# Expert numbers loaded four at a time, and the routing before the expert loop put in another order

## What was changed

The expert numbers are read with a call that loads several registers at once, on TensorE, ScalarE and VectorE; the later eleven are read at the third block on TensorE and ScalarE. On ScalarE the exponential of the gates comes before the rows of the second norm, with its table loaded ahead. On GpSimd two scatters stand between the third and the fourth power. The prefix sums over the tiles of a half, made by two VectorE additions, are made by more rank products. The context products of a half lie in two neighbouring banks and are reduced in one instruction. On VectorE the first expert numbers come before the comparisons, and the second half's weights between the two sets of comparisons. The diff, cut to its core:

```diff
-XA_BANKS = (4, 6, 5, 7)
+XA_BANK = (6, 4)
...
+        def expert_numbers(engine, lo, hi):
+            _, values = nc.values_load_multi_w_load_instructions(expert_u[0:1, lo:hi], engines=[engine], min_val=0,
+                                                                 max_val=E - 1)
+            return list(values)
...
@@ gpsimd
-            for n in range(4):
-                lo = 4 * (n % 2)
+            def deviation(n):
+                lo = HB * (n % 2)
                 pool.wait_ge(var_ready, n + 1)
...
-            for n in range(2):
-                pool.wait_ge(x2_ready, HB * (n + 1))
+            def sort_rows(n, lo, hi):
+                pool.wait_ge(x2_ready, hi)
                 pool.wait_ge(weight_ready, n + 1)
                 pool.wait_ge(slot_ready, n + 1)
-                for b in range(HB * n, HB * n + HB):
+                for b in range(lo, hi):
                     nc.gpsimd.indirect_dma_start(out=xs_dram.ap(),
...
+            for n in range(3):
+                deviation(n)
+            pool.wait_ge(xs_cleared, 16)
+            pool.wait_ge(number_ready, B)
+            sort_rows(0, 0, HB // 2)
+            deviation(3)
+            sort_rows(0, HB // 2, HB)
+            sort_rows(1, HB, B)
...
@@ tensor
-                    i = mm(bank[7][0:S, E * b:E * b + E], ctxT[:, b, :], gwc, start=True, stop=True)
+                    i = mm(bank[0][0:S, E * b:E * b + E], ctxT[:, b, :], gwc, start=True, stop=True)
...
+            width = (1 + HB) * E
+            def earlier_half():
+                for b in range(HB):
+                    mm(bank[1][:, 0:width], ones_pp[:],
+                       stat("gm0", (HB + b) * E, E).unsqueeze(1).broadcast_to([P, 1 + HB, E]), start=(b == 0), stop=False)
+                pe.wait_ge(carry_ready, 1)
+                mm(bank[1][:, 0:width], ones[:], stat("carry")[0:1, :], start=False, stop=False)
             def ranks(n):
-                out = bank[n][:, 0:(1 + HB) * E]
-                if n == 1:
-                    pe.wait_ge(carry_ready, 1)
-                    mm(out, ones_pp[:], stat("exc0", HB * E, E).unsqueeze(1).broadcast_to([P, 1 + HB, E]),
-                       start=True, stop=False)
-                    mm(out, ones[:], stat("carry")[0:1, :], start=False, stop=False)
                 pe.wait_ge(sel_ready, n + 1)
-                mm(out, before[:], stat(f"gm{n}", E, (1 + HB) * E), start=(n == 0), stop=False)
-                pe.wait_ge(nsel_ready, n + 1)
-                mm(out, ones_pp[:], stat(f"exc{n}"), start=False, stop=True).then_inc(rank_mm, 1)
+                mm(bank[n][:, 0:width], before[:], stat(f"gm{n}", HB * E, width), start=(n == 0), stop=False)
+                for k in range(1, 1 + HB):
+                    i = mm(bank[n][:, 0:width], ones_pp[:], stat(f"gm{n}", (HB - k) * E, width),
+                           start=False, stop=(k == HB))
+                i.then_inc(rank_mm, 1)
...
             context_values(1)
+            earlier_half()
             ranks(1)
...
             pe.wait_ge(expert_ready, 1)
-            experts = [pe.value_load(expert_u[0:1, j:j + 1], min_val=0, max_val=E - 1) for j in range(NS)]
+            experts = expert_numbers(mybir.EngineType.PE, 0, EARLY)
             for s in range(NB + 2):
...
-                if s == 0:
+                if s == 2:
                     pe.wait_ge(expert_ready, 2)
-                if s + NS < NB:
-                    experts.append(pe.value_load(expert_u[0:1, s + NS:s + NS + 1], min_val=0, max_val=E - 1))
+                    experts += expert_numbers(mybir.EngineType.PE, EARLY, NB)
                 if s >= 2:
...
@@ scalar
-            second_norm(0)
-            gate_weights(0)
-            second_norm(1)
-            gate_weights(1)
+            nc.scalar.preload_act_table(ACT.Exp)
+            for n in range(2):
+                act.wait_ge(nmr_ready, n + 1)
+                act.wait_ge(std_ready, 3 + n)
+                gate_weights(n)
+                second_norm(n)
             nc.scalar.preload_act_table(ACT.Gelu)
             act.wait_ge(expert_ready, 1)
-            experts = [act.value_load(expert_u[0:1, j:j + 1], min_val=0, max_val=E - 1) for j in range(NS)]
+            experts = expert_numbers(mybir.EngineType.Activation, 0, EARLY)
...
-            act.wait_ge(expert_ready, 2)
-            experts += [act.value_load(expert_u[0:1, j:j + 1], min_val=0, max_val=E - 1) for j in range(NS, NB)]
             for j in range(NB):
+                if j == 2:
+                    act.wait_ge(expert_ready, 2)
+                    experts += expert_numbers(mybir.EngineType.Activation, EARLY, NB)
...
@@ vector
             def select(n):
...
                 v.tensor_tensor(gm, gm, half("gsm", n).unsqueeze(2).broadcast_to(he), ALU.is_equal
                                 ).then_inc(sel_ready, 1)
-                dve.wait_ge(sel_ready, n + 1)
-                step(v.tensor_tensor(stat(f"pre{n}", 2 * E, HB * E), stat(f"gm{n}", E, HB * E),
-                                     stat(f"gm{n}", 0, HB * E), ALU.add))
-                settle()
-                v.tensor_tensor(stat(f"exc{n}", E, HB * E), stat(f"pre{n}", 2 * E, HB * E), stat(f"pre{n}", 0, HB * E),
-                                ALU.add).then_inc(nsel_ready, 1)
...
             shift_and_scale(1)
+            first_experts()
             choose(0)
+            token_weights(1)
             choose(1)
-            token_weights(1)
-            first_experts()
+
             dve.wait_ge(expert_ready, 1)
-            experts = [dve.value_load(expert_u[0:1, j:j + 1], min_val=0, max_val=E - 1) for j in range(NS)]
+            experts = expert_numbers(mybir.EngineType.DVE, 0, EARLY)
...
             dve.wait_ge(expert_ready, 2)
-            experts += [dve.value_load(expert_u[0:1, j:j + 1], min_val=0, max_val=E - 1) for j in range(NS, NB)]
+            experts += expert_numbers(mybir.EngineType.DVE, EARLY, NB)
```

More of the change, by code:

```diff
@@ L63, in sem @@
             return ctx.enter_context(nc.semaphore(name))
-        bank = [ctx.enter_context(nc.psum_tensor(f"bank{i}", [P, BANK], F32)) for i in range(8)]
+        banks = ctx.enter_context(nc.psum_tensor("banks", [P, 8, BANK], F32))
+        bank = [banks[:, i, :] for i in range(8)]
         ident = sb("ident", [P, P])
@@ L185, in program @@
         minus_half, pads_zero = sem("minus_half"), sem("pads_zero")
-        route_const, sel_ready, nsel_ready, rank_mm = (sem("route_const"), sem("sel_ready"), sem("nsel_ready"),
+        route_const, sel_ready, rank_mm = (sem("route_const"), sem("sel_ready"),
                                                        sem("rank_mm"))
@@ L209, in program @@
                         ("gmx", B), ("grs", B), ("gp", B * E), ("gs", B * E), ("nmr", B), ("gsm", B),
-                        ("gm0", (2 + HB) * E), ("gm1", (2 + HB) * E), ("pre0", (2 + HB) * E), ("pre1", (2 + HB) * E),
-                        ("exc0", (1 + HB) * E), ("exc1", (1 + HB) * E), ("cmp", E * 8), ("tri", E * E),
+                        ("gm0", (1 + 2 * HB) * E), ("gm1", (1 + 2 * HB) * E), ("cmp", E * 8), ("tri", E * E),
                         ("nb0", E), ("nb", E), ("start", E), ("base", E), ("cum", 2 * E), ("room", E), ("move", E),
@@ L224, in program, with xa, xa_of @@
         steps = ITERS * CH
+        def expert_numbers(engine, lo, hi):
+            _, values = nc.values_load_multi_w_load_instructions(expert_u[0:1, lo:hi], engines=[engine], min_val=0,
+                                                                 max_val=E - 1)
+            return list(values)
+        def xa(n):
+            return banks[:, XA_BANK[n]:XA_BANK[n] + 2, 0:2 * DE].rearrange("p k (b c) -> p k b c", b=2)
+        def xa_of(b):
+            return xa(b // HB)[:, b % HB // 2, b % 2, :]
         def slot_rows(t):
@@ L275, in _ @@
             for n in range(2):
-                for pad in (stat(f"gm{n}", 0, E), stat(f"gm{n}", (1 + HB) * E, E), stat(f"pre{n}", 0, 2 * E),
-                            stat(f"exc{n}", 0, E)):
+                for pad in (stat(f"gm{n}", 0, HB * E), stat(f"gm{n}", 2 * HB * E, E)):
                     nc.gpsimd.memset(pad, 0.0).then_inc(pads_zero, 1)
@@ L347, in _ @@
             pool.wait_ge(minus_half, 1)
-            for n in range(4):
-                lo = 4 * (n % 2)
+            def deviation(n):
+                lo = HB * (n % 2)
                 pool.wait_ge(var_ready, n + 1)
-                nc.gpsimd.tensor_tensor(stat("rstd", lo, 4), stat("sd", lo, 4), stat("mhalf").broadcast_to([P, 4]),
+                nc.gpsimd.tensor_tensor(stat("rstd", lo, HB), stat("sd", lo, HB), stat("mhalf").broadcast_to([P, HB]),
                                         ALU.pow).then_inc(std_ready, 1)
-            pool.wait_ge(xs_cleared, 16)
-            pool.wait_ge(number_ready, B)
-            for n in range(2):
-                pool.wait_ge(x2_ready, HB * (n + 1))
+            def sort_rows(n, lo, hi):
+                pool.wait_ge(x2_ready, hi)
```

(71 more changed lines are left out.)

## What the kernel has to compute

```python
x = _layernorm(x + _L0_attn_ref(x, L0_attn_w_qkv, L0_attn_w_conv, L0_attn_w_fc, L0_attn_b_fc), axis=-1)
x = _layernorm(x + _L0_xattn_ref(x, ctx_1024, ctx_1024), axis=-1)
x = _layernorm(x + _L0_ffn_ref(x, ...), axis=-1)
# inside _L0_ffn_ref, x_flat is (1024, 128):
router_logits = x_flat @ gate_w                          # (1024, 8)
router_probs = jax.nn.softmax(router_logits, axis=-1)
expert_idx = jnp.argmax(router_probs, axis=-1)
expert_w = jnp.take_along_axis(router_probs, expert_idx[:, None], axis=1)[:, 0]
for e in range(NUM_EXPERTS):
    h = jax.nn.gelu(x_flat @ w1[e] + b1[e], approximate=False)
    y = h @ w2[e] + b2[e]
    sel = expert_idx == e
    out = out + jnp.where(sel, expert_w, 0.0)[:, None] * y
```

## Where the time went without the edit

| quantity | value |
|---|---|
| time, median of 3 runs | 232.3 us (231.59 to 233.0) |
| profiled execution, its own time | 231.16 us |
| profiled execution, span | 229.4 us |
| PE busy | 189.3 us, 83% of the span |
| PEld busy | 163.0 us, 71% |
| DVE busy | 133.4 us, 58% |
| ACT busy | 94.2 us, 41% |
| POOL busy | 73.9 us, 32% |
| mean granted TensorE clock | 0.927 of full speed |

### Its profile

How to read it: one execution, slowest core, us unless ns; L and a number is a source line. 1 busy time by engine, 2 the same in 40 slices (tenths; PEclk the granted TensorE clock), 3 DMA queues, 4 the chain that set the end, 5 groups by cost and what they waited for, 6 DMA issues and landing times. The chain is left out here.

```text
span 229.4 us, 11126 instructions
## 1 busy us (share of the span) xinstructions
PE 189.3 (83%) x4881; PEld 163.0 (71%) x4881; DVE 133.4 (58%) x401; ACT 94.2 (41%) x253; POOL 73.9 (32%) x157
## 2 busy tenths in 40 slices
PE   1999869959999948799999799999941956999930
PEld 1979747647665748799999679999831545999930
DVE  0426973859985154477776335253769511898880
ACT  2427723693776411233333136342252205566600
POOL 5360004335555000000000008511015720399984
PEclk9999979979999997999999999999965697999995
DMA  6959200000000000000000000009900134001000
GB/s 212 317 159 323 78 0 0 9 0 3 0 3 3 3 3 6 3 0 0 0 0 4 3 3 3 3 3 339 278 17 12 60 84 115 3 34 36 22 4 5
DMA packets 12499, 12.32 MB, mean 54 GB/s; under 512 B 902, under 2 KB 9633, under 8 KB 12467
## 3 DMA queue, kind: packets, MB, share of 16 engines
q1 hardware_dynamic: 11731, 10.81, 15.5%
q0 software_dynamic: 736, 1.06, 1.4%
HBM read 9.79 MB, written 2.53 MB: 54 GB/s over the span
## 5 line engine op out<-in xcount | busy, mean ns | idle before, releaser
L589 PE MATMUL bank<-V 32*32 32x64 f32 x1536 | 27.9, 217 | 7.2 <-issue 6.2
L589 PEld LDWEIGHTS bank<-V 32*32 32x32 f32 x1536 | 24.3, 107 | 9.1 <-issue 9.0
L876 ACT ACTIVATE V<-bank 128x512 f32<-128x512 f32 x20 | 11.9, 597 | 34.6 <-PE bank L597 34.6
L597 PE MATMUL bank<-MM,WT 32*32 32x64 f32 (+1 forms) x1536 | 25.9, 214 | 0.0
L1071 DVE SCALAR_TENSOR_TENSOR MM<-V,bank 128x512 f32<-128x512 f32 x20 | 13.8, 688 | 19.8 <-PE bank L589 19.8
L597 PEld LDWEIGHTS bank<-MM,WT 32*32 32x32 f32 x1536 | 23.3, 107 | 0.7 <-issue 0.7
L333 POOL MEMSET WT<- 128x1950 f32 x1 | 1.7, 1733 | 66.6 <-PE bank L597 66.6
L942 ACT ACTIVATE GG<-bank,b1T 128x128 f32<-128x128 f32 x60 | 17.1, 375 | 13.8 <-PE bank L766 13.8
L780 PE MATMUL bank<-E,GG 128*128 x120 | 16.6, 286 | 1.4 <-ACT GG L942 1.4
L766 PE MATMUL bank<-qkl,GG 128*128 128x128 f32 x120 | 16.3, 281 | 0.6 <-ACT qkl L932 0.6
L377 POOL DMA_INDIRECT out_x<-qkl,number_u x15 | 15.8, 1051 | 2.2 <-issue 1.5
(11 more groups left out here) (216 smaller groups left out, 416.2 us busy)
## 6 DMA issues: line engine op xcount, KB each, us to landing
w1s<-in_L_ffn_w SPq DMA_DIRECT2D x1, 2048.0 KB, 10.9
wqkv<-in_L_attn_w_qkv SPq DMA_DIRECT2D x3, 512.0 KB, 5.4
Tt<-padded_taps SPq DMA_DIRECT2D x1, 1024.0 KB, 5.9
sorted_tokens<-WT SPq DMA_DIRECT2D x1, 975.0 KB, 9.8
WT<-sorted_tokens SPq DMA_DIRECT2D x1, 585.0 KB, 4.5
x_sb<-in_x SPq DMA_DIRECT2D x1, 512.0 KB, 4.0
wfc<-in_L_attn_w_fc SPq DMA_DIRECT2D x1, 512.0 KB, 7.8
A<-in_L_ffn_b SPq DMA_DIRECT2D x1, 512.0 KB, 7.4
```

Of the source, the lines that this page charges most:

```text
L589: i = mm(bank[c % 2][quad(q), 64 * (g % GC):64 * (g % GC) + 64], V[quad(q), g, 0, :], V[quad(q), g], start=True, stop=True)
L597: i = mm(bank[2 + c % 2][quad(q), 64 * (g % GC) + M * last:64 * (g % GC) + 64], Q[quad(q), g, :], MM[quad(q), g, 1 if last else 0:2, :], s ...
L876: nc.scalar.mul(V[:, GC * c:GC * c + GC], ps, 0.25).then_inc(V_ready, 1)
```

## A guess before measuring

Bound: VectorE's routing and GpSimd's scatters up to the second token load, then expert-number loads. Loads about 2.2 us earlier and the third block's gelu near 191 move the loop 2.7 us: 229.5 us, 227.6 to 231.2 (8 in 10).

## Measured

New time over old: 1.0108, so slower.

The changed kernel takes 234.42 us (median of 42 runs) against 232.77 us before (42 runs). The ratio of the comparable runs is 1.0108, with a 95% interval of 1.0082 to 1.0133: about 2.5 us slower, where a gain of 2.7 us was expected. Some executions of either kernel fall into a slower state and are left out of the ratio, which is why it differs a little from the quotient of the medians.

What follows compares the result with a forecast made beforehand.

Steps and rivals of the forecast that it cites:

- three multi-loads, an estimated 1.5 to 2.4 us in all: Joined expert-number loads on ScalarE and TensorE, between the first gelus and the third block, priced from ScalarE's 0.5 us a load.
- the forecast of 191: Third block's gelu on ScalarE, claimed to begin near 191 instead of 193.7, after the multi-loads.
- The first scatters near 171: GpSimd's first scatters claimed to start near 171 instead of 174.96.
- the fifth near 178.2: GpSimd's fifth scatter claimed to start near 178.2 instead of 180.47.
- the table near 188: Second token load that TensorE waits for, claimed to land about 2.2 us earlier, near 188.
- the loop's 1.9 us a block: Expert loop claimed to keep 1.9 us a block and move as a whole, 2.2 to 3.5 us earlier.
- The second half's slot numbers: Second slots claimed only some 0.7 us earlier, as five rank matmuls instead of two stand behind the second selection.
- the forecast 178.2: Second half's weights, at 178.99 before the change, claimed to come near 178.2.
- The way to the other side: Late power and weights, four-number load costing four loads, TensorE's lump before the first down product: 233.0 us; slower 0.05.

## Looking back

### Why the prediction was wrong

**The main cause.** Before the change TensorE loads one expert number in each block, at 0.5 to 0.6 us each, and the loads are spread over the loop. The change puts eleven of them into one lump directly ahead of the first down products (a block's second group of products, behind its gelu). The lump takes 4.7 us (188.4 to 193.1), and TensorE is idle for 3.73 of them. With TensorE's loads put back alone, everything else of the change kept, the kernel takes 227.81 us against 231.62 before it on the same chip, ratio 0.9835 (0.9739 to 0.9930), where the whole change has 1.0108.

**The step that failed** is the term "three multi-loads, an estimated 1.5 to 2.4 us in all", from 0.5 us for one load on ScalarE. It took the 0.5 us as the price of one load instruction, whatever it loads, and counted three of them. There is one load instruction for the eleven numbers, which takes 1.34 us on TensorE, and then a register operation with a range check for each number, 0.3 us apiece, which does not shrink at all when loads are joined. So a joined number costs 4.7 / 11 = 0.43 us, where a single one costs 0.5 to 0.6. With the checks of that one load left out, the gap ahead of the down products fell from 3.73 to 0.41 us and the kernel took 229.08 us.

**Where the lump stands.** The prediction set ScalarE's and TensorE's loads side by side and let the third block's gelu, on ScalarE, decide when the loop gets going. That gelu came at 191.76, 0.8 us after the forecast of 191, as ScalarE's own lump of 3.7 us (187.9 to 191.5) stood ahead of it. But the down products of the first block stand behind TensorE's lump in the order of its queue, and everything after waits for them. On ScalarE the new place of the loads helped: before, its first gelu waited 6.02 us for twelve single loads, and with eleven of them moved behind the second gelu it starts at 186.62 instead of 191.51; with the routing alone it stayed at 191.65. That gain is one of place, since the first gelu no longer stands behind the lump at all. On TensorE there was nothing to win: with one load in each block it is busy without a gap from 196 to 202 us. No run has TensorE's joined load at another place, so what it would cost there stays open.

**The clock was left out.** TensorE idles 3.73 us, and its clock stays at half speed for longer: over 196 to 202 us it is 0.71 of full (1.2 GHz for part of it, 2.4 for the rest), where it was 1.00 before. Against the kernel before, the first down products start 0.48 us later (193.27 against 192.79) and the first output store 1.68 us later (201.79 against 200.11), so most of the loss arises between the two. With TensorE's loads put back alone, the fourth block's up products start 3.6 us earlier than in the changed kernel (191.76 against 195.35) and the first output store 5.15 us earlier (196.64 against 201.79): 1.6 us lie between the two, while the changed kernel's blocks run at half clock. That the clock makes these 1.2 and 1.6 us is read from the rows; no run holds the clock fixed. The Trainium skill, "TensorE: Matmul & The Clock Gate", section "Part 1: The HAM clock gate", says that the gate knows two states, chosen by how busy TensorE has been recently. The rows agree, with a group of down products of 2.07 us at 193.27, behind the gap, and one of 1.06 us at 200.10, for equal work.

**What was right** (forecast, and measured in brackets). The first scatters near 171 (171.13), the fifth near 178.2 (178.15), the table near 188 (188.32), the loop's 1.9 us a block once it runs. The second half's slot numbers came 1.4 us earlier (174.72 against 176.09), not 0.7, and its weights at 177.01 instead of the forecast 178.2. But the routing alone, with all loads as before, was worth nothing: ratio 0.9976 (0.9923 to 1.0028). Its early table meets a ScalarE that still loads numbers until 191.65.

**The way to the other side.** The prediction also told how the change could lose: TensorE pays its loads in one lump ahead of the first down product, the last power and the second weights come late, and the time is 233.0 us, 0.7 us over the 232.3 it started from. Power and weights were not late (173.66 against 173.76, and 177.01 against 178.99). Only the lump came, and it cost more than all three were given, 1.0108 of the time or 2.5 us. The lump was listed but not priced from rows; eleven numbers times the 0.5 us seen before would have given over 5 us, close to the 4.7 measured.

The joined loads alone, without the new routing, cost 3.1 us (234.75 against 231.62, ratio 1.0135, 1.0092 to 1.0179). The loss is theirs.

### What to carry to other kernels

Register loads are not counted as busy, but they hold up the queue that they stand in: price them per number, not per instruction, and ask what stands behind them in that queue. Here the loads that TensorE made one at a time under products that were running cost no visible time; joined and put in one place they became a wait. Time parts of a change apart: here the routing alone was worth nothing and the joined loads alone cost 1.35%, yet the routing, with joined loads on ScalarE and VectorE but not on TensorE, was worth 1.65%.

### What the runs showed of the hardware

A load of one expert number from SBUF into a register took 0.30 us on TensorE and 0.27 on ScalarE; on TensorE one of four took 0.54 and one of eleven 1.34: about 0.115 us for each number more, (1.342 - 0.538) / 7. The Trainium skill, "Runtime: NRT & Kernel Launch", section "Instruction fetch mechanics", gives about 200 ns a register for loads from device memory. No run here loads from there; from SBUF a single load took more than that, and a number in the load of eleven less, 1.342 / 11 = 0.12 us. The register operation with its check took 146 to 147 ns and 18 ns (medians) on TensorE and ScalarE, 183 and 23 on VectorE, and with what lies between them 0.23 us a number on ScalarE, as the chain of waits of the kernel after shows (start, length, what; ACTq is ScalarE's queue):

```profile
189.11 0.15 ACTq L228
...
189.34 0.16 ACTq L228
...
192.91 0.36 issue
193.27 0.79 PE banks L800 x2
```

The chain runs through ScalarE's lump and not TensorE's. It enters TensorE over 0.36 us of "issue", the time between a gelu that the down products did not need and their start. A releaser that had other reasons to end just then is worth a look at the queue of the waiting engine itself.
